# One ring of seven PSUM banks and bursts of four score pairs in the attention stage of a transformer layer with routed experts

## The diff under test

- PSUM: the banks of rows, columns and rounds become one ring of seven. Each product takes the next bank in program order, and waits until the product seven turns before it has been read.
- TensorE's order: four pairs (eight products) one after the other, then the value product of the four pairs before, then the rounds of that block, up to two. Before, it was two pairs, a value product or nothing, and a round or nothing.
- The split of x (transposed) and of q and k: ScalarE copies the bank to SBUF as it is, and GpSimd makes the high and the low part from there. Before, ScalarE wrote the high part, and VectorE the low part from the bank.
- GpSimd's list runs in another order, ScalarE takes the exponentials of a block first and then the rounds' banks, and VectorE's small operations sit at other units.
- Three bodies instead of one are written out ahead of the loop.

```diff
 ROUNDS = [
-    (0, 1, "x1T0", -2), (0, 3, "x1T1", -2), (0, 5, "peak3", -1), (0, 7, "turn1", -1), (0, 9, "xT0", 1),
-    (0, 11, "logit", -2), (0, 13, "xT1", 1), (0, 15, "logitT", -2),
-    (1, 3, "qk0", 1), (1, 5, "peak0", 0), (1, 7, "turn2", -1), (1, 11, "qk1", 1), (1, 15, "qk2", 1),
-    (2, 1, "place", -2), (2, 3, "qk3", 1), (2, 5, "peak1", 0), (2, 7, "turn3", -1), (2, 11, "oT0", -1), (2, 13, "oT1", -1),
-    (2, 15, "proj0", -1),
-    (3, 3, "proj1", -1), (3, 5, "peak2", 0), (3, 7, "turn0", 0), (3, 11, "v0", 1), (3, 15, "v1", 1),
+    (0, 0, "xT0", 1), (0, 0, "xT1", 1), (0, 1, "turn1", -1), (0, 1, "peak3", -1),
+    (0, 2, "x1T0", -2), (0, 2, "x1T1", -2), (0, 3, "logit", -2),
+    (1, 0, "logitT", -2), (1, 0, "qk0", 1), (1, 1, "turn2", -1), (1, 1, "peak0", 0), (1, 2, "qk1", 1), (1, 3, "qk2", 1),
+    (2, 0, "place", -2), (2, 0, "qk3", 1), (2, 1, "turn3", -1), (2, 1, "peak1", 0), (2, 2, "oT0", -1), (2, 2, "oT1", -1),
+    (2, 3, "proj0", -1),
+    (3, 0, "proj1", -1), (3, 1, "turn0", 0), (3, 1, "peak2", 0), (3, 2, "v0", 1), (3, 3, "v1", 1),
 ]
 NAMES = [r[2] for r in ROUNDS]
 OFFSET = {r[2]: r[3] for r in ROUNDS}
-AT = {(s, j): [r[2] for r in ROUNDS if r[:2] == (s, j)] for s in range(4) for j in range(UNITS)}
+AT = {(s, c): [r[2] for r in ROUNDS if r[:2] == (s, c)] for s in range(4) for c in range(TILES)}
+BY_DVE = [n for n in NAMES if n.startswith(("turn", "proj", "place")) or n == "logitT"]
+BY_ACT = [n for n in NAMES if n not in BY_DVE]
+
+
+BANKS = 7
+TURNS = []
+for s_ in range(4):
+    for c_ in range(TILES):
+        for j_ in range(HG * c_, HG * c_ + HG):
+            TURNS += [("rows", s_ * UNITS + j_), ("cols", s_ * UNITS + j_)]
+        TURNS += [("round", n_) for n_ in AT[s_, c_]]
+TURNS += [("spare", 0)] * (-len(TURNS) % BANKS)
+BANK = {turn: i % BANKS for i, turn in enumerate(TURNS)}
+
+
+def cols_of(s):
+
+    return (s + 2) % 4, -1 if s < 2 else 0
 
...
+
+    def before(self, turn):
+
+        i, ago = TURNS.index(turn) - BANKS, 0
+        while True:
+            if i < 0:
+                i, ago = i + len(TURNS), ago + 1
+            kind, which = TURNS[i]
+            if self.known and self.b - ago < -1:
+                return "none", 0, 0
+            off = {"rows": 0, "cols": cols_of(which // UNITS)[1] if kind == "cols" else 0, "spare": 0,
+                   "round": OFFSET.get(which, 0)}[kind]
+            if kind != "spare" and self.on(off - ago):
+                return kind, which, ago
+            i -= BANKS
+
+
...
-        ps_rows = [psum(f"ps_rows{i}", [P, SEQ]) for i in range(ROWS)]
-        ps_cols = [psum(f"ps_cols{i}", [P, SEQ]) for i in range(2)]
+        ps = [psum(f"ps{i}", [P, SEQ]) for i in range(BANKS)]
         ps_pv = psum("ps_pv", [P, SEQ])
-        ps_round = [psum(f"ps_round{i}", [P, SEQ]) for i in range(2)]
 
...
-                        wait_emptied(sp, s_free, it.emptied("qk3", off - 1))
+                        sp.wait_ge(s_lo, (b + off) * 4 + 4)
...
+                if it.on(1):
+                    for n in range(KT):
+                        wait_emptied(pool, s_free, it.emptied(f"xT{n}"))
+                        settle(pool, s_waited_pool)
+                        pool.tensor_copy(x_t_hi[:, n, :], x_t[:, n, :]).then_inc(s_xhi, 1)
+                        pool.wait_ge(s_xhi, (b + 1) * KT + (n + 1))
+                        pool.tensor_tensor(x_t_lo[:, n, :], x_t[:, n, :], x_t_hi[:, n, :].bitcast(F32),
+                                           ALU.subtract).then_inc(s_xlo, 1)
+                    par = (it.odd + 1) % 2
+                    for n in range(4):
+                        wait_emptied(pool, s_free, it.emptied(f"qk{n}"))
+                        settle(pool, s_waited_pool)
+                        pool.tensor_copy(qk_hi[par][:, n, :], qk[n % 2][:]).then_inc(s_hi, 1)
+                        pool.wait_ge(s_hi, (b + 1) * 4 + (n + 1))
+                        pool.tensor_tensor(qk_lo[par][:, n, :], qk[n % 2][:], qk_hi[par][:, n, :].bitcast(F32),
+                                           ALU.subtract).then_inc(s_lo, 1)
+                if it.on(-2):
+                    pool.wait_ge(s_slot, b - 1)
+
+                    pool.wait_ge(s_fill, (b - 1) * (16 * EXPERTS) if it.filling else 16 * EXPERTS * per)
+                    settle(pool, s_waited_pool)
+                    for k in range(TOPK):
+                        for t in range(TILES):
+                            c = k * TILES + t
+                            pool.indirect_dma_start(
+                                table, bass.IndirectOffsetOnAxis(ap=slot[:, c:c + 1], axis=0), row[it.odd][:, t, :], None,
+                                bounds_check=table.shape[0] - 1, oob_is_err=False).then_inc(s_scatter, 16)
...
+            def wait_bank(it, turn):
+
+                kind, which, ago = it.before(turn)
+                if kind == "rows":
+                    wait(pe, s_max, (it.b - ago) * ALL + (which + 1))
+                elif kind == "cols":
+                    g, off = cols_of(which // UNITS)
+                    wait(pe, s_exp, (it.b + (off - ago)) * ALL + (UNITS * g + which % UNITS + 1))
+                elif kind == "round":
+                    wait_emptied(pe, s_free, it.emptied(which, -ago))
...
-                        result_of("xT1")
+                        pe.wait_ge(s_xlo, (b + 1) * KT + KT)
...
-                    for j in range(UNITS):
-
-                        if it.on(0):
-                            if j == 0:
-                                pe.wait_ge(s_stack[s], (b + 1) * (16 * 4 * TERMS))
+                    for c in range(TILES):
+                        for j in range(HG * c, HG * c + HG):
+
                             n = s * UNITS + j
-
-                            last_use = n - ROWS if n >= ROWS else (ALL - 1 - (ALL - 1 - n) % ROWS) - ALL
-                            wait(pe, s_max, b * ALL + (last_use + 1))
-                            half_, h, t = rows_unit(j)
-                            part = slice(HALF * half_, HALF * half_ + STACK)
-                            pe.matmul(ps_rows[n % ROWS][:], q_stack[s][part, h, t * P:(t + 1) * P],
-                                      k_stack[s][part, h, :], start=True, stop=True).then_inc(s_rows, 1)
-
-                        g, off = (s + 2) % 4, -1 if s < 2 else 0
+                            if it.on(0):
+                                if j == 0:
+                                    pe.wait_ge(s_stack[s], (b + 1) * (16 * 4 * TERMS))
+                                    settle(pe, s_waited_pe)
+                                wait_bank(it, ("rows", n))
+                                half_, h, t = rows_unit(j)
+                                part = slice(HALF * half_, HALF * half_ + STACK)
+                                pe.matmul(ps[BANK["rows", n]][:], q_stack[s][part, h, t * P:(t + 1) * P],
+                                          k_stack[s][part, h, :], start=True, stop=True).then_inc(s_rows, 1)
+
+                            g, off = cols_of(s)
+                            if it.on(off):
+                                if j == 0:
+                                    pe.wait_ge(s_aug[g], (b + (off + 1)) * 32)
+                                    settle(pe, s_waited_pe)
+                                wait_bank(it, ("cols", n))
+                                t, h, half_ = j // HG, j % HG // 2, j % 2
+                                part = slice(HALF * half_, HALF * half_ + STACK + AUG)
+                                pe.matmul(ps[BANK["cols", n]][:], k_stack[g][part, h, t * P:(t + 1) * P],
+                                          q_stack[g][part, h, :], start=True, stop=True).then_inc(s_cols, 1)
+
+                        t = c - 1
+                        g, off = cols_of(s if t >= 0 else s - 1) if s or t >= 0 else (1, -1)
+                        t %= TILES
                         if it.on(off):
-                            if j == 0:
-                                pe.wait_ge(s_aug[g], (b + (off + 1)) * 32)
-                            wait(pe, s_exp, (b + off) * 64 + (16 * g + j - 1))
-                            t, h, half_ = j // HG, j % HG // 2, j % 2
-                            part = slice(HALF * half_, HALF * half_ + STACK + AUG)
-                            pe.matmul(ps_cols[j % 2][:], k_stack[g][part, h, t * P:(t + 1) * P], q_stack[g][part, h, :],
-                                      start=True, stop=True).then_inc(s_cols, 1)
-
-                        if j % HG == 1:
-                            t = j // HG - 1
-                            g, off = ((s + 2) % 4, -1 if s < 2 else 0) if t >= 0 else ((s + 1) % 4, -1 if s < 3 else 0)
-                            t %= TILES
-                            if it.on(off):
-                                if t == 0:
-                                    wait(pe, s_pvout, (b + off) * GROUPS + g)
-                                pe.wait_ge(s_exp, (b + off) * 64 + (16 * g + HG * (t + 1)))
-                                par = (it.odd + off) % 2
```

(153 more changed lines are left out.)

34 lines of the change are left out of this document (15 added, 19 removed).

## What the kernel has to compute

```python
qkv = (x @ w_qkv).reshape(b, s, 3, N_HEADS, HEAD_DIM)
q, k, v = jnp.moveaxis(qkv, 2, 0)
scores = jnp.einsum('bqhd,bkhd->bhqk', q, k) * SCALE
attn = jax.nn.softmax(scores, axis=-1)
out = jnp.einsum('bhqk,bkhd->bqhd', attn, v).reshape(b, s, d)
return out @ w_proj + b_proj
...
x = _layernorm(x + _L0_attn_ref(x, L0_attn_w_qkv, L0_attn_w_proj, L0_attn_b_proj), axis=-1)
x = _layernorm(x + _L0_ffn_ref(x, L0_ffn_Wg, L0_ffn_W1, L0_ffn_W2), axis=-1)
```

## Baseline

| | before |
|---|---|
| median of 3 runs | 3576.72 us (3572.92 to 3578.58) |
| profiled execution, own time | 3576.59 us |
| its span | 3574.8 us |
| PE busy | 3336.9 us (93%) |
| DVE busy | 2485.7 us (70%) |
| ACT busy | 1995.0 us (56%) |
| POOL busy | 1157.6 us (32%) |

### One profiled run, no edit

How to read it: one execution, slowest core, us unless ns; L and a number is a source line. 1 busy time by engine, 2 the same in 40 slices (tenths; PEclk the granted TensorE clock), 3 DMA queues, 4 the chain that set the end, 5 groups by cost and what they waited for, 6 DMA issues and landing times. The chain is left out here.

```text
span 3574.8 us, 68687 instructions
## 1 busy us (share of the span) xinstructions
PE 3336.9 (93%) x19714; PEld 2121.6 (59%) x19714; DVE 2485.7 (70%) x5865; ACT 1995.0 (56%) x3877; POOL 1157.6 (32%) x925
## 2 busy tenths in 40 slices
PE   6999999999999999999999869999999999999960
PEld 3444444444444444444444358888888888888850
DVE  6888888888888888888888545545454545554439
ACT  2776667677776767776777534444444444444420
POOL 1013132131313222231313243534353435343334
PEclk8999999999999999999999979999999999999985
DMA  3445445332323323332323244444434434442439
GB/s 101 145 151 159 149 153 163 103 99 78 100 80 91 90 81 95 85 98 75 99 79 91 63 86 63 76 63 69 61 66 63 75 53 72 68 60 46 61 68 335
DMA packets 397972, 340.78 MB, mean 95 GB/s; under 512 B 257720, under 2 KB 315456, under 8 KB 397632
## 3 DMA queue, kind: packets, MB, share of 16 engines
q1 hardware_dynamic: 334656, 252.20, 26.9%
q0 software_dynamic: 58368, 67.74, 11.1%
q10 hardware_dynamic: 4608, 16.78, 1.2%
HBM read 89.92 MB, written 152.17 MB: 68 GB/s over the span
## 5 line engine op out<-in xcount | busy, mean ns | idle before, releaser
L889 DVE TENSOR_REDUCE peak<-ps_rows 128x1 f32<-128x512 f32 x2048 | 1339.6, 678 | 328.4 <-PE ps_rows L564 321.2
L655 ACT ACTIVATE probs<-ps_cols 128x512 f32<-128x512 f32 x2048 | 1121.2, 602 | 294.3 <-PE ps_cols L574 289.2
L1098 PE MATMUL ps_hid<-x_hi,stack 128*128 128x512 f32 x2560 | 805.1, 396 | 32.6 <-DVE x_lo L1191 28.1
L574 PE MATMUL ps_cols<-stack 50*128 50x512 f32 x2048 | 799.8, 460 | 6.4 <-ACT probs L655 6.1
L564 PE MATMUL ps_rows<-stack 48*128 48x512 f32 x2048 | 767.4, 451 | 38.8 <-issue 28.7
L1068 POOL DMA_INDIRECT x<-out,token x320 | 504.1, 1575 | 800.2 <-ACT out L1154 670.1
L1197 DVE TENSOR_TENSOR hid<-ps_hid,act_in 128x512 f32<-128x512 f32 x320 | 219.0, 688 | 599.7 <-ACT act_in L1140 599.5
L1098 PEld LDWEIGHTS ps_hid<-x_hi,stack 128*128 128x128 f32 x2560 | 477.0, 189 | 142.2 <-DVE x_lo L1191 28.2
L564 PEld LDWEIGHTS ps_rows<-stack 48*128 48x128 f32 x2048 | 316.3, 187 | 402.6 <-DVE peak L889 279.3
L587 PE MATMUL ps_pv<-probs,v 128*17 128x512 f32 x4096 | 543.6, 603 | 1.2 <-ACT probs L655 1.2
L1098 PE MATMUL ps_hid<-x_lo,stack 128*128 128x512 f32 x1280 | 505.9, 395 | 0.0
(11 more groups left out here) (131 smaller groups left out, 3596.6 us busy)
## 6 DMA issues: line engine op xcount, KB each, us to landing
stack<-qk_hi SPq DMA_DIRECT2D x1024, 64.0 KB, 2.2
expert_rows<-blank SPq DMA_DIRECT2D x80, 520.0 KB, 3.7
quarters<-expert_rows SPq DMA_DIRECT2D x320, 128.0 KB, 2.7
stack<-qk_lo SPq DMA_DIRECT2D x512, 64.0 KB, 2.2
xs<-in_L_attn_x SPq DMA_DIRECT2D x32, 512.0 KB, 3.3
x<-row SPq DMA_DIRECT2D x32, 512.0 KB, 3.6
fy<-x SPq DMA_DIRECT2D x32, 512.0 KB, 4.7
out<-fz ACTq DMA_DIRECT2D x32, 512.0 KB, 4.9
```

What stands on the lines that cost most here:

```text
L574: pe.matmul(ps_cols[j % 2][:], k_stack[g][part, h, t * P:(t + 1) * P], q_stack[g][part, h, :], start=True, stop=True).then_inc(s_cols, 1)
L655: act.activation(probs[:, j % RING, :], ps_cols[j % 2][:], ACT.Exp, scale=SCALE).then_inc(s_exp, 1)
L889: dve.tensor_reduce(peak[s % 2][:, u:u + 1], ps_rows[n % ROWS][:], AX.X, ALU.max, negate=True).then_inc(s_max, 1)
L1098: last = pe.matmul(ps_hid[f % 2][:, part, :], w[c.par][k][:, cols], xx[c.odd][:, k, :], start=i == 0, stop=i == 3 * KT - 1)
```

## Forecast, written ahead of the run

TensorE was taken to bound the attention stage; +3.8 and +2.4 us less what was given back made +4.2 us per sequence, times 32: +134 us, so 3711 us, range 3580 to 3800.

## On the chip

Slower: a run takes 5.1% more time than it did.

| | before | changed |
|---|---|---|
| median | 3577.65 us (8 runs, 3572.92 to 3581.09) | 3760.70 us (8 runs, 3752.59 to 3762.44) |
| ratio to before | | 1.051 (95% interval 1.0498 to 1.0521) |
| span of the profiled execution | 3574.8 us | 3758.6 us |
| last value product starts | 2035.5 us | 2225.3 us |
| first product of the experts' stage starts | 2090.5 us | 2278.3 us |

The account below looks back on a forecast made before the run.

Parts of the forecast that it names:

- The plain wait: In four-pair bursts, the eighth matmul waits for the first bank's reduction; 0.23 us more, sixteen times a sequence: +3.8 us.
- Turns: Where a turn's bank must come free, the third pair starts at 1.65 us; +0.6 four times: +2.4 us per sequence.
- Projections and routing: Bursts where a projection's bank must come free may wait as after turns; no size given, routing not mentioned.
- What was given back: Per sequence in attention, TensorE regains 1.0 us of idle time and an estimated 1 us at rounds and value products.
- The split moved to GpSimd: Subtractions go to GpSimd, idle for most of the time; their latency has most of a stage to hide in.
- VectorE's relief: In attention, six subtractions per sequence leave VectorE, which is not the bound, so they gain nothing.
- The way to the other side: Better overlap inside bursts, banks free in time and fewer matmul changes save some 2 us per sequence: 3515 us; faster 0.22.

## Looking back

### Why the prediction was right, and which of its terms were off

The prediction said slower, 3711 us with a range of 3580 to 3800. The kernel took 3760.7 us, 5.1% more than before. The direction and the mechanism were right; the loss was forecast at 134 us and measured at 183.

**Main cause.** TensorE sets the pace of the attention stage, and the change puts eight score products in one burst on a ring of seven PSUM banks. The eighth can't start before VectorE has taken the maximum from the first one's bank, and nothing else is in TensorE's list that it could do meanwhile. In half of the bursts an earlier product waits longer still, for a bank of the rounds that VectorE reads late. The sixteen bursts of a sequence went from 23.7 to 32.0 us, and the period, the time from one sequence to the next, from 61.6 to 68.3. Shown by three runs: with the value product put back between the second and the third pair the kernel took 3592.75 us, 168 us less, with ring and GpSimd's split as changed; with only the first maximum of each burst made 0.26 us shorter (it read 256 of the 512 columns) it took 3641.62 us, 119 less; with the other three maxima of each burst shortened in this way instead it took 3759.98, no change, although three times as much was taken from VectorE.

**The plain wait: right, its size too small.** The prediction had the eighth product start at 1.24 us and the burst end at 1.56, from VectorE's start 0.54 us behind the product, 0.66 us for the maximum, 0.05 to go on, and 0.32 for the last product. Measured: 1.28 and 1.70. Of the 0.14 us that were missing, 0.04 were a reading: the timeline of before has 0.68 us for that maximum and 0.73 from its start (1206.45) to TensorE's next load (1207.18), which makes 1.27. The other 0.10 are the last term: 0.32 is what the second of two pairs costs, but a column product that starts by itself, behind its row product and not together with it, takes 0.42 until the value product starts. Over sixteen bursts the surplus against four pairs of before is 5.8 us (16 times 1.70 less 1.34). The prediction had 3.8, and sixteen times its own 0.23 would have been 3.7. This is the larger part of the shortfall.

**Turns: right.** A turn's bank was to come free late, hold the third pair until 1.65 us and add 0.6 us to four bursts, 2.4 us. Measured: the column product of the third pair starts at 1.61 us, and the burst takes 2.28 against 1.71, four times, 2.3 us.

**Projections and routing: named in part, but not counted.** The prediction said of projections only that they may do the same, said nothing of routing, and left both out of the sum. Two bursts at 2.38 us cost 1.3 us, and two behind a routing bank at 2.05 cost 0.7. With VectorE reading turns and projections ahead of the first maximum, the kernel took 3710.03 us, which shows that this order matters, and also its limit: the first maximum then starts later, and the eighth product waits for it.

**What was given back: too low.** 2.0 us were forecast. The value products and rounds take 1.6 us less, and some two-pair bursts of before took longer than 0.67 us (0.87 behind a turn, 1.13 behind a transpose of the routing, some of them with a wait for ScalarE's exponential): 23.7 us were 2.3 more than 32 times 0.67, and that surplus is gone. Together 3.9 us. So both sides of the sum were too small, the loss by more: 10.1 us of loss less 3.9 leaves about 6.2, beside a measured 6.7 per period. That the forecast came within 50 us owes something to luck, as the two errors offset each other in part. The 32 periods of the sum are not all alike either. The first sequence's first projection starts at 141.3 us before and 141.9 changed; thirty sequences later it starts at 1992.9 and 2187.5, 6.5 us per sequence; the last period is 6.7 us shorter in the changed kernel (42.4 against 49.1).

**The split moved to GpSimd: taken to cost nothing, which is not what it does alone.** In the kernel before, with this part of the change alone, the time was 3629.12 us, 47 more than before, with a granted clock of 0.958 against 0.967 over the execution. In the changed kernel little of that is likely to be left, since with the same split and the value product moved back the time was 10 us above before; no run has the new order with the old split. Why the split costs so much more in the old order stays open.

**VectorE's relief: right that it is worth nothing, but there was little of it.** The six subtractions that left VectorE took 0.68 us each, 131 us in the whole stage, yet its busy time over the execution fell only from 2485.7 to 2441.3 us. More than half of what left came back in small operations that became longer beside GpSimd's work: additions of `count` went from 154 to 448 ns in the mean, copies of `peak_parts` from 239 to 444. In a stretch of 600 us it was busy for 503 us before and for 448 after, but that is mostly the longer period: per sequence it is 51.7 and 51.0 us.

**The way to the other side.** It held that pairs inside a burst overlap better. They do: behind the second pair the third and the fourth follow 0.23 and 0.24 us after the one before, where every two pairs of before took 0.67 until what followed. But the gain is used up at once, because TensorE then stands at the eighth product.

### What to carry to other kernels

A ring of buffers has to be judged against the longest run of writes that the bounding engine makes without other work in between: here, with one bank fewer than the burst has products, every burst paid the full latency of the reader, although the reader was idle for a quarter of the time. Put work of the bounding engine that needs no new bank between the first use of a bank and its next one, and look at both ends of the ring: the value product in the middle cured one wait and opened a smaller one behind short rounds. To tell a latency from a load, shorten the one operation in the wait, and then the others: here 0.26 us in the wait gave 119 us, and three times as much outside of it nothing.

### What the runs showed of the hardware

Some small operations of VectorE with operands in SBUF were held up while GpSimd worked. In the changed kernel, VectorE's and GpSimd's rows side by side:

```profile
1220.26 1.28 POOL L466 TENSOR_TENSOR qk_lo<-qk,qk_hi 128x512 fp32r<-128x512 f32 x1
...
1220.72 0.84 DVE L847 TENSOR_TENSOR count<-count,both 128x8 f32<-128x8 f32 x1
...
1224.56 1.28 POOL L466 TENSOR_TENSOR qk_lo<-qk,qk_hi 128x512 fp32r<-128x512 f32 x1
...
1224.74 1.13 DVE L941 CAST peak_parts<-peak 128x16 fp32r<-128x16 f32 x1
```

Both of VectorE's operations end 0.02 to 0.03 us behind GpSimd's (1221.56 and 1221.54, 1225.87 and 1225.84), while such an addition takes 0.15 to 0.16 us when GpSimd rests (154 ns in the mean before the change). The maxima, read from PSUM, kept their length, 678 ns before and 680 changed. The Trainium skill, page "GPSIMD Engine Reference", section "1. Specifications", says that GpSimd shares its SBUF interfaces with VectorE, in contention with VectorE's instructions that have two SBUF inputs or run in a two-port mode. By that, the trace agrees for the addition, which has two SBUF inputs, and for the maximum, which has none; the copy has one, and whether it ran in a two-port mode no run here shows. In the changed kernel TensorE wasn't seen to wait for those operations: with the same work on GpSimd and only the value product moved, the kernel came back to 10 us above before.

In this kernel the first and the last matmul of a kind take longer than those between. Five rows of the timeline of the kernel before, around one q and k round of six products:

```profile
1243.12 0.50 PE L499 MATMUL ps_round<-x_t_hi,w_qk_hi 128*128 128x512 f32 x1
1243.47 0.40 PE L499 MATMUL ps_round<-x_t_lo,w_qk_hi 128*128 128x512 f32 x1
1243.70 0.40 PE L499 MATMUL ps_round<-x_t_hi,w_qk_lo 128*128 128x512 f32 x1
...
1244.40 0.40 PE L499 MATMUL ps_round<-x_t_hi,w_qk_lo 128*128 128x512 f32 x1
1244.73 0.49 PE L564 MATMUL ps_rows<-stack 48*128 48x512 f32 x1
```

The first takes 0.35 us until the next, the second 0.23, and the last 0.33 until a score product. The Trainium skill, page "TensorEngine Tiling (Array Packing)", section "Key Properties", says that changing the tiling mode drains TensorE; that agrees with the last 0.33 here, between full-height products and those of 48 rows.
